# The 74-row tile in four 32-column lanes of TensorE's array, third from the end

**Profile.** How to read it: one execution, slowest core, us unless ns; L and a number is a source line. 1 busy time by engine, 2 the same in 40 slices (tenths; PEclk the granted TensorE clock), 3 DMA queues, 4 the chain that set the end, 5 groups by cost and what they waited for, 6 DMA issues and landing times.

```text
span 237.8 us, 3364 instructions
## 1 busy us (share of the span) xinstructions
PE 217.9 (92%) x1234; PEld 119.4 (50%) x1234; DVE 159.5 (67%) x280; ACT 49.0 (21%) x62; POOL 74.0 (31%) x84
## 2 busy tenths in 40 slices
PE   7899999959999999999999999999999999999400
PEld 6755555524555555555555555555555555767300
DVE  0792687219962999289999999990680590499732
ACT  4598099304002000001200200200200200400000
POOL 4363098100000000007546646644033023014080
PEclk9769999997999999999999999999999999999965
DMA  7999199791008970510001001001000000001010
GB/s 205 393 416 265 61 187 199 126 233 39 0 5 200 211 145 0 137 39 16 17 17 22 18 19 23 17 19 21 0 11 17 0 11 19 0 6 30 0 18 7
DMA packets 33424, 18.82 MB, mean 79 GB/s; under 512 B 30873, under 2 KB 30881, under 8 KB 33413
## 3 DMA queue, kind: packets, MB, share of 16 engines
q1 hardware_dynamic: 30505, 16.94, 31.8%
q0 software_dynamic: 1536, 1.40, 3.0%
q10 hardware_dynamic: 1372, 0.35, 0.7%
HBM read 11.54 MB, written 0.71 MB: 52 GB/s over the span
## 4 chain that ended last, share of the span: by engine, by line
PE 72%; DVE 7%; DMA 6%; issue 5%; SPq 3%; ACT 2%; POOL 2%; POOLq 1%; DVEq 0%
PE acc L562 69%; DVE RL L379 3%; POOL row_b L251 2%; DMA prod<-wt_dram 2%; DMA RL<-RH 2%; PE acc L571 2%; SPq L185 1%; DMA row_b<-y_scratch,idx 1%; PE tp L551 1%; ACT RH L268 1%; SPq L192 1%; DVE RH L373 1%; DVE idx L464 1%; DVE prod L450 1%; POOLq L52 1%
## 5 line engine op out<-in xcount | busy, mean ns | idle before, releaser
L562 PE MATMUL acc<-RH,RT 128*128 128x512 f16 (+4 forms) x735 | 159.5, 347 | 2.4 <-DMA RL<-RH 2.4
L562 PEld LDWEIGHTS acc<-RH,RT 128*128 (+2 forms) x735 | 72.5, 101 | 65.8 <-issue 4.7
L562 PE MATMUL acc<-RL,RT 128*128 128x512 f16 (+7 forms) x385 | 96.2, 347 | 0.0
L251 POOL DMA_INDIRECT row_b<-y_scratch,idx x44 | 51.4, 1168 | 138.0 <-DVE idx L464 127.9
L562 PEld LDWEIGHTS acc<-RL,RT 128*128 (+4 forms) x385 | 38.5, 100 | 33.5 <-issue 1.3
L450 DVE SCALAR_TENSOR_TENSOR prod<-A,c,prod 128x1354 f32<-128x1354 f32 x10 | 16.1, 1613 | 26.7 <-ACT prod L311 26.7
L311 ACT ACTIVATE prod<-acc,t1s 128x1354 f32<-128x1354 f32 x10 | 13.9, 1386 | 95.6 <-PE acc L562 83.1
L410 DVE SCALAR_TENSOR_TENSOR row_b<-A,row_a 128x1354 bf16<-128x1354 f32 (+1 forms) x11 | 16.5, 1566 | 9.4 <-DMA row_a<-col_scratch 9.4
L457 DVE TENSOR_TENSOR prod<-prod,row_a 128x1354 f32<-128x1354 f32 (+4 forms) x15 | 17.9, 1192 | 5.7 <-DMA row_a<-col_scratch 5.2
L410 DVE SCALAR_TENSOR_TENSOR row_a<-A,row_b 128x1354 bf16<-128x1354 f32 (+1 forms) x11 | 16.5, 1565 | 6.8 <-DMA row_b<-col_scratch 6.8
L379 DVE SCALAR_TENSOR_TENSOR RL<-A,rdS,RH 128x1354 f16<-128x1354 f32 (+1 forms) x11 | 18.1, 1646 | 1.9 <-ACT RH L268 1.9
(11 more groups left out here) (68 smaller groups left out, 65.2 us busy)
## 6 DMA issues: line engine op xcount, KB each, us to landing
A<-adj_dram SPq DMA_DIRECT2D x10, 677.0 KB, 9.9
row_a<-col_scratch SPq DMA_DIRECT2D x2, 677.0 KB, 5.1
row_b<-y_scratch,idx POOLq DMA_INDIRECT x44, 2.5
row_b<-col_scratch SPq DMA_DIRECT2D x1, 677.0 KB, 4.4
A<-adj_dram SPq DMA_DIRECT2D x1, 391.4 KB
prod<-xt_dram SPq DMA_DIRECT2D x1, 338.5 KB, 5.1
y_scratch<-prod ACTq DMA_DIRECT2D x1, 320.0 KB
row_b<-x_dram SPq DMA_DIRECT2D x1, 320.0 KB
```

The source lines that it names most:

```text
L251: pool.indirect_dma_start(z[0:m, i % 2, k, :], None, y_dram[:, :], bass.IndirectOffsetOnAxis(ap=idx[0:m, i % 2, k:k + 1], axis=0)).then_in ...
L562: last = nc.tensor.matmul(acc[0:m, place, a:z_], RT[0:rows_k, block_k, bass.ds(i * P, m)], moving[0:rows_k, k, a:z_], start=k == 0 and n = ...
```

**Old kernel.**

| what | value |
|---|---|
| median of 3 runs | 238.44 us (238.04 to 240.01) |
| span of the profiled execution | 237.8 us |
| PE (TensorE matmul) busy | 217.9 us, 92% |
| PEld (weight load, overlaps PE) busy | 119.4 us, 50% |
| DVE (VectorE) busy | 159.5 us, 67% |
| ACT (ScalarE) busy | 49.0 us, 21% |
| POOL (GpSimd) busy | 74.0 us, 31% |
| PE's share of the chain that ended last | 72% |

**Task.**

```python
def _laplacian(A):
    d = jnp.sum(A, axis=-1)
    dinv = 1.0 / jnp.sqrt(d)
    return A * dinv[:, None] * dinv[None, :]
S = _laplacian(A)
S = I + sigmoid(theta[0]) * S + sigmoid(theta[1]) * (S @ S)
S = _laplacian(S)
rank = jnp.argsort(jnp.argsort(-S, axis=-1), axis=-1)
S = S * jnp.where(rank < 4, 1.0, 0.0)          # the four largest of every row
out = _layernorm(x + (S @ x) @ W.T + b)
```

**Modification.** The order of the tiles becomes 0 to 7, then the 74-row tile (10), then 8 and 9, so that a full tile of 128 rows is now the last one, cut into the same five chunks. The 74-row tile is computed in another way: its rows are cut into three strips of 32, 32 and 10 rows, each the stationary operand of a matmul that uses 32 columns of the array (a lane). Three lanes compute the first 1016 columns of a strip each, and the fourth lane computes the last 338 columns of all three strips, one after the other, into PSUM partitions 96 to 127. For each of the 32 terms there are nine matmuls and nine weight loads in place of three. ScalarE takes this tile out of PSUM with one copy of 1016 columns and three of 338. This tile and tile 8 are now written out instruction by instruction rather than in the loop. Elsewhere the place in the order, q, takes over from the tile's number, i.

```diff
     LAST_CHUNKS = [(0, 2 * BANK, N), (1, BANK, BANK + P), (0, 0, BANK), (0, BANK + P, 2 * BANK - P),
                    (1, 2 * BANK - P, 2 * BANK)]
+    SEQ = [*range(T - 3), T - 1, T - 3, T - 2]
+    QS = T - 3
+    STRIP = 32
+    SIDE = N // 4
+    MAIN = N - SIDE
+    STRIPS = [(r, min(r + STRIP, LAST)) for r in range(0, LAST, STRIP)]
...
-            transposed(range(7, T))
+            transposed(SEQ[7:])
...
-            def take_product(i):
-                g, s, m = i % 2, i % SLOTS, rows(i)
-                act.wait_ge(acc_ready, i + 1)
-                if i < SLOTS:
+            def take_product(q):
+                g, s, m = q % 2, q % SLOTS, rows(SEQ[q])
+                act.wait_ge(acc_ready, q + 1)
+                if q < SLOTS:
                     act.wait_ge(y_stored, 32)
                 else:
-                    act.wait_ge(picked, i - SLOTS + 1)
-                nc.scalar.activation(prod[0:m, s, :], acc[0:m, g, 0:N], ACT.Copy,
-                                     scale=t1s[0:m, :]).then_inc(prod_ready, 1)
-
-            def take_std(i):
-                m = rows(i)
-                act.wait_ge(mv_ready, i + 1)
-                nc.scalar.activation(std[0:m, i % 2:i % 2 + 1], mv[0:m, i % 2, 1:2], ACT.Sqrt,
+                    act.wait_ge(picked, q - SLOTS + 1)
+                if q != QS:
+                    nc.scalar.activation(prod[0:m, s, :], acc[0:m, g, 0:N], ACT.Copy,
+                                         scale=t1s[0:m, :]).then_inc(prod_ready, 1)
+                    return
+                nc.scalar.activation(prod[0:m, s, 0:MAIN], acc[0:m, g, 0:MAIN], ACT.Copy, scale=t1s[0:m, :])
+                for n, (r0, r1) in enumerate(STRIPS):
+                    side = slice(3 * STRIP, 3 * STRIP + r1 - r0)
+                    done = nc.scalar.activation(prod[r0:r1, s, MAIN:N], acc[side, g, n * BANK:n * BANK + SIDE],
+                                                ACT.Copy, scale=t1s[side, :])
+                done.then_inc(prod_ready, 1)
+
...
-            for i in range(T - 1):
-                dve.wait_ge(prod_ready, i + 1)
-                add_first_order(i)
-                if i == 0:
+            for q in range(T - 1):
+                m = rows(SEQ[q])
+                dve.wait_ge(prod_ready, q + 1)
+                add_first_order(q)
+                if q == 0:
                     dve.wait_ge(row_landed[2], 16)
-                scale_columns(i, 0, N)
-                then(nc.vector.max(top[0:P, :], prod[:, i % SLOTS, :]))
-                pick(i)
-                if i == 0:
+                scale_columns(q, 0, N)
+                then(nc.vector.max(top[0:m, :], prod[0:m, q % SLOTS, :]))
+                pick(q)
...
-            last = prod[0:LAST, (T - 1) % SLOTS, :]
+                if q >= 2:
+                    normalise(q - 2)
+                if q >= 1:
+                    combine(q - 1)
+
+            i = SEQ[-1]
+            last = prod[:, (T - 1) % SLOTS, :]
             dve.wait_ge(first_order, 1)
-            then(nc.vector.tensor_tensor(last[:, (T - 1) * P:N], last[:, (T - 1) * P:N], ident[0:LAST, 0:LAST], ALU.add))
...
-            with pe.Fori(2, T - 2, 2) as i:
+            with pe.Fori(2, QS, 2) as i:
                 for h in range(2):
                     pe.wait_ge(prod_ready, i + (h - 1))
                     pe.wait_ge(rt_ready, i + (h - 1))
                     for k in range(T):
                         last = products(h, i + h, P, k)
                     last.then_inc(acc_ready, 1)
+
+            def strips(k):
+
+                if k < T - 1:
+                    terms = [(P, k, RH), (P, k, RL), (P, BH + k, RH)]
+                else:
+                    terms = [(P, BH + BL - 2, RH), (K2, BH + BL - 1, RL)]
+
+                def piece(n, lane, r, at, a, z_):
+                    rows_k, block_k, moving = terms[n]
+                    r0, r1 = STRIPS[r]
+                    return nc.tensor.matmul(acc[lane * STRIP:lane * STRIP + r1 - r0, 0, at:at + z_ - a],
+                                            RT[0:rows_k, block_k, (T - 1) * P + r0:(T - 1) * P + r1],
+                                            moving[0:rows_k, k, a:z_],
+                                            start=k == 0 and n == 0, stop=k == T - 1 and n == len(terms) - 1)
+
+                for n in range(len(terms)):
+                    for r in range(3):
+                        piece(n, r, r, 0, 0, BANK)
+                    piece(n, 3, 0, 0, MAIN, N)
+                    piece(n, 3, 1, BANK, MAIN, N)
+                    for r in range(3):
+                        piece(n, r, r, BANK, BANK, MAIN)
+                    last = piece(n, 3, 2, 2 * BANK, MAIN, N)
+                return last
+
+            pe.wait_ge(prod_ready, QS - 1)
+            pe.wait_ge(rt_ready, QS - 1)
+            for k in range(T):
+                last = strips(k)
+            last.then_inc(acc_ready, 1)
+            pe.wait_ge(prod_ready, QS)
+            pe.wait_ge(rt_ready, QS)
+            for k in range(T):
+                last = products(1, T - 3, P, k)
+            last.then_inc(acc_ready, 1)
             pe.wait_ge(rt_ready, T - NT)
             for c, (g, a, z_) in enumerate(LAST_CHUNKS):
 
                 pe.wait_ge(prod_ready, T - 2 + g if c < len(LAST_CHUNKS) - 1 else T + 1)
                 for k in range(T):
-                    last = products(g, T - 1, LAST, k, [(a, z_)])
+                    last = products(g, SEQ[-1], P, k, [(a, z_)])
                 last.then_inc(last_chunk, 1)
```

More of the change, by code:

```diff
@@ L222, in _ @@
             sp.dma_start(xres[0:LAST, T - 1, :], x[(T - 1) * P:N, :]).then_inc(xres_landed, 16)
-            for i in range(T):
-                sp.wait_ge(o_ready, i + 1)
-                sp.dma_start(out[i * P:i * P + rows(i), :], o[0:rows(i), i % 2, :]).then_inc(o_stored[i % 2], 16)
+            for q, i in enumerate(SEQ):
+                sp.wait_ge(o_ready, q + 1)
+                sp.dma_start(out[i * P:i * P + rows(i), :], o[0:rows(i), q % 2, :]).then_inc(o_stored[q % 2], 16)
             sp.wait_ge(o_stored[0], 16 * (T - T // 2))
@@ L244, in _ @@
             pool.wait_ge(y_stored, 32)
-            for i in range(T):
+            for q, i in enumerate(SEQ):
                 m = rows(i)
-                pool.wait_ge(picked, i + 1)
-                if i >= 2:
-                    pool.wait_ge(z_used, i - 1)
+                pool.wait_ge(picked, q + 1)
+                if q >= 2:
+                    pool.wait_ge(z_used, q - 1)
                 for k in range(TOPK):
-                    pool.indirect_dma_start(z[0:m, i % 2, k, :], None, y_dram[:, :],
-                                            bass.IndirectOffsetOnAxis(ap=idx[0:m, i % 2, k:k + 1], axis=0)
-                                            ).then_inc(z_landed[i % 2][k], 16)
+                    pool.indirect_dma_start(z[0:m, q % 2, k, :], None, y_dram[:, :],
+                                            bass.IndirectOffsetOnAxis(ap=idx[0:m, q % 2, k:k + 1], axis=0)
+                                            ).then_inc(z_landed[q % 2][k], 16)
         @block.scalar
@@ L302, in _, with take_std @@
                           y_sb[0:LAST, (T - 1) * C:T * C]).then_inc(y_stored, 16)
-            def take_product(i):
-                g, s, m = i % 2, i % SLOTS, rows(i)
-                act.wait_ge(acc_ready, i + 1)
-                if i < SLOTS:
+            def take_product(q):
+                g, s, m = q % 2, q % SLOTS, rows(SEQ[q])
+                act.wait_ge(acc_ready, q + 1)
+                if q < SLOTS:
                     act.wait_ge(y_stored, 32)
                 else:
-                    act.wait_ge(picked, i - SLOTS + 1)
-                nc.scalar.activation(prod[0:m, s, :], acc[0:m, g, 0:N], ACT.Copy,
-                                     scale=t1s[0:m, :]).then_inc(prod_ready, 1)
-            def take_std(i):
-                m = rows(i)
-                act.wait_ge(mv_ready, i + 1)
-                nc.scalar.activation(std[0:m, i % 2:i % 2 + 1], mv[0:m, i % 2, 1:2], ACT.Sqrt,
+                    act.wait_ge(picked, q - SLOTS + 1)
[9 more added lines that the diff above has]
+                done.then_inc(prod_ready, 1)
+            def take_std(q):
+                m = rows(SEQ[q])
+                act.wait_ge(mv_ready, q + 1)
+                nc.scalar.activation(std[0:m, q % 2:q % 2 + 1], mv[0:m, q % 2, 1:2], ACT.Sqrt,
                                      bias=eps[0:m, :]).then_inc(std_ready, 1)
@@ L336, in _ @@
             act.wait_ge(c0_ready, 1)
-            nc.scalar.activation(prod[0:LAST, (T - 1) % SLOTS, :], A[0:LAST, T - 1, :], ACT.Copy,
-                                 scale=c0[0:LAST, T - 1:T]).then_inc(first_order, 1)
+            nc.scalar.activation(prod[:, (T - 1) % SLOTS, :], A[:, SEQ[-1], :], ACT.Copy,
+                                 scale=c0[:, SEQ[-1]:SEQ[-1] + 1]).then_inc(first_order, 1)
             take_std(T - 3)
@@ L445, in _ @@
```

(47 more changed lines are left out.)

**After the run.** New time over old: 0.9726, so faster.

The changed kernel takes 231.96 us (median of 4 runs, 231.08 to 233.65), against 239.22 us for the kernel before in the same comparison (4 runs, 238.04 to 240.41). The ratio is 0.9726 with a 95% interval of 0.9661 to 0.9791: by the ratio about 6.5 us faster, while the two medians lie 7.3 us apart.

What follows compares the result with a forecast made beforehand. The prediction took TensorE's matmuls alone to bound the kernel from 60 us to 204 us. It summed 238.4 - 3.0 (lanes) + 0.2 (tail) = 235.6 us and predicted 235.5 us, range 233.7 to 238.6.

Steps and rivals of the forecast that it cites:

- What bounds the kernel there: From 60 us to 204 us TensorE's matmuls alone are the chain that ends last; a tile's time is paid in full.
- The price of a plain tile: On TensorE, 32 terms of 1354 columns take 18.28 us at the full granted clock, 0.571 us a term.
- That the lanes overlap: In the 74-row tile, four lanes streaming together carry 1014 or 1016 columns a term: 13.7 us, 4.6 us less.
- The way to a slower kernel: Fourth lane's 1014 columns in series: the tile takes 27.4 us, the kernel 247.5 us; chance 0.12 for slower by over 1%.
- What the issue of nine pieces costs: In the 74-row tile, 0.056 us a piece leaves 2.2 us gain, 0.03 us leaves 3.5 us; about 3 us taken.
- The lanes' term of the sum: Gain on TensorE from computing the 74-row tile in lanes, issue included: about 3 us, entered as -3.0 us.
- What the tail costs: At the kernel's end, 128 rows are handled instead of 74, with the same columns: 0.2 us added.
- ScalarE's extra copies and VectorE's pace: Copies, 1.40 us before, perhaps 2.5 now, hide behind tile 8's matmuls; VectorE, 8.67 us of work per 18.28 us tile, follows.

**Why the prediction was wrong.**

The main cause of the gain is that the lanes stream at the same time and at the full rate, so that the 74-row tile costs the columns of its fullest lane. It took 13.89 us, where a plain tile of 1354 columns takes 18.51 us; 18.51 * 1016 / 1354 is 13.89. With the fourth lane taken away (three lanes of 1354 columns) the tile took 18.55 us and the kernel 235.93 us, the same as 235.94 us for the tile computed in the plain way in the same place. That is 4.6 us for the fourth lane. A second, separate cause adds about 2.1 us: the last gathers of the kernel now fetch 128 rows and not 74.

- **What bounds the kernel there: right.** TensorE's matmuls were named as the whole chain from 60 us to 204 us, with a tile's time paid in full. After the change they are again the chain without a gap from 139.87 to 197.71 us. The price of a plain tile was read a little low, 18.28 us, from a stretch that wasn't cut at the tile's start; it is 18.51 us.
- **That the lanes overlap: right.** The way to a slower kernel, a fourth lane that streams other columns and so runs in series with the three others, at 247.5 us, didn't come. The Trainium skill, TensorEngine Tiling (Array Packing), section Tiling Modes, says that different tiles can run their weight loads and matmuls in parallel; this trace agrees, with 290 matmuls and 290 loads in 13.90 us.
- **What the issue of nine pieces costs: wrong, and the first step that failed.** The prediction let issue eat a third of the 4.6 us, from an upper bound of 0.056 us for a matmul with its load and an assumed 0.03 us for each issue, and took 3 us. The bound was a poor one, as the prediction said itself: it came from 128-column matmuls, whose own columns take 0.054 us. The 0.03 us had no row behind it. With the pieces cut to 32 columns, a matmul with its load took 8.3 ns across the lanes (27 in 0.225 us) and a term 0.075 us, far under the 0.43 us of its columns. The same page of the Trainium skill, section Instruction Overhead, has about 60 cycles of overhead for each matmul on this chip. The trace agrees if they are counted within one lane: the lane with three pieces a term took 25 ns a piece, 60 cycles at the granted 2.4 GHz. It does not agree for all lanes together, where 8.3 ns are 20 cycles. Whether the lane or the common issue set the 0.075 us was not tried. The lanes' term of the sum was 4.6 us and not 3.
- **What the tail costs: wrong, in sign.** The prediction added 0.2 us because the last tile now has 128 rows and not 74. The tail got 2.2 us shorter (15.5 to 13.3 us). A gather of 74 rows keeps GpSimd 1.35 us and one of 128 rows 0.95 us, and the last one lands after 3.27 and 2.42 us. The kernel before with nothing changed but its last gathers, to 128 rows, took 236.03 us in place of 238.04; the new order without lanes took 235.94. Both durations stood in the chain of the kernel before already, 0.94 us for a gather of 128 rows at 215.14 us and 1.35 us for one of 74 rows at 227.46 us: more rows were assumed to cost more, without a row behind it, and the two were not compared.
- **Why 74 rows are dear.** With 80 rows each gather took 0.90 us and with 96 rows 0.91 us, and the kernel 2.0 and 1.5 us less than before, in one run each. The four gathers of 74 rows moved as 256 packets, those of 80, 96 and 128 rows as 128. A gather of 74 rows carried its data in two equal parts of 37 rows, and one of 80, 96 or 128 rows in sixteen parts of 5, 6 or 8 rows. The Trainium skill, DMA: Bandwidth & Descriptors, section Why a DMA increments its semaphore by 16 and not by 1, says that a transfer is spread over the largest number of engines up to 16 that divides the outer size of both its sides. By that rule it is 2 for 74, and 16 for 80, 96 and 128. The trace agrees: it shows 2 parts and 16 parts. It does not record which engine moved a packet.
- **ScalarE's extra copies and VectorE's pace: right.** In the tile after the lanes ScalarE was busy 3.01 us, against 1.57 us with the single copy, hidden behind 18.5 us of matmuls (the four copies took 2.7 us, where 2.5 were expected); VectorE had 8.67 us of work in the 13.90 us of the lanes.

The sum as it should have been: 238.0 - 4.6 - 2.1 = 231.3 us on the chip of the experiments, a ratio of 0.972, inside the measured 0.9661 to 0.9791. The profiled pair differs by 1.7 us more, which arose ahead of the third tile from the end. The same stretch was 1.3 to 2.0 us shorter in three runs whose TensorE program was that of the kernel before, so nothing says that it comes from the change.

**What to carry to other kernels.**

Where an output tile fills only part of TensorE's columns, count the columns that each 32-column lane has to stream and let the idle lanes take a share: here the time followed the fullest lane exactly, with nine pieces a term costing nothing extra. Give a gather on the critical path a row count that is a multiple of 16, even if it fetches rows that nobody reads (80, 96 and 128 were cheap and 74 was not; no other count was tried), and put the odd tile where its transfers are hidden. An upper bound on issue that is read from wide matmuls says nothing about narrow ones in separate lanes.

**What the runs showed of the hardware that was not expected.**

- Indirect gathers of 74 rows of 256 bytes kept GpSimd busy for 1.35 us and landed after 3.3 us (median); with 80 rows it was 0.90 and 2.4 us, with 128 rows 0.94 and 2.4 us.
- A gather of 74 rows moved its data in two equal parts of 37 rows; one of 80, 96 or 128 rows moved it in sixteen parts.
- TensorE ran pairs of weight load and 32-column matmul, spread over four lanes, at 8.3 ns a pair, 27 pairs in 0.225 us; within the lane that had three of each nine it was 25 ns a pair.
- A weight load of 32 or 10 columns lasts about as long in the trace as one of 128 (97, 87 and 98 ns), but loads for different lanes overlap: 290 of them fit into 11.30 us of load time.
- After about 220 such pairs in less than 2 us TensorE stood for 1.99 us without a releaser. What stopped it wasn't tried; a 16 KB packet of the instruction queue was under way when it began. The changed kernel, with 288 pairs in 13.89 us, has no such stop.
